# A two-layer sequence kernel: the FFN's gate and up projections by Strassen's seven products

## The chip, the cores and the metric

The kernel runs on one core of one Trainium2 chip. The metric is device time in microseconds, here the median of three runs. Profiles come from one further execution of the same program. Engines are named as in the profile: PE (TensorE's matmuls), PEld (its weight loads), DVE (VectorE), ACT (ScalarE), POOL (GpSimd) and SP (the queue that issues every DMA of this kernel).

## The reference, cut to what matters

Four blocks follow one another on `x` of shape (4, 512, 512), each with a layer norm ahead of it and a residual sum behind it: an HGRN layer (three projections, a scan over the sequence, a back projection), a gated FFN, causal attention with 16 heads, and a linear layer with a routed LoRA. The change concerns the second block, and the hand-over to it and from it:

```python
gate = jnp.einsum('bsd,hd->bsh', x, w_gate)      # D = 512 in, 2048 hidden
up = jnp.einsum('bsd,hd->bsh', x, w_up)
gated = jax.nn.silu(gate) * up
return jnp.einsum('bsh,dh->bsd', gated, w_down)
...
x = x + _L0_attn_ref(_layernorm(x, axis=-1), ...)
x = x + _L0_ffn_ref(_layernorm(x, axis=-1), L0_ffn_w_gate, L0_ffn_w_up, L0_ffn_w_down)
x = x + _L1_attn_ref(_layernorm(x, axis=-1), L1_attn_Wqkv, L1_attn_Wo)
```

## The kernel before, in words

There are B = 4 batch rows of L = 512 positions. Every fp32 operand is split into two fp16 tiles, a high part and the rest (`_h`, `_l`), and every product is three matmuls into one fp32 PSUM bank: high by high, high by rest, rest by high (`mm3`). ACT writes a high part (L678, L687, L769), DVE the rest (L909, L944, L1103). `project` makes a 128 x 512 tile of a projection out of four `mm3`, that is 12 matmuls of 512 columns; `back` makes 128 positions of a back projection in the same way.

Each engine has its own program in `build`, in an order written out by hand; semaphores tie the programs together. An engine works strictly through its own list, so a wait holds up everything behind it.

- **HGRN**, `hgrn_step(b)` for b = 0 to 3. PE makes twelve projections (forget, input and output gate, four tiles each) and then the back projection, chunk by chunk. For each tile ACT takes sigmoids out of PSUM, POOL multiplies two of them (`mix`, L1334), DVE scans (L1002) and makes `u`, `u_h` and `u_l` (L1014, L721, L1020) as the back projection's input. ACT squares the output gate (L716) and POOL sums the squares (`add_square`, L1339); a small fp32 matmul (L439) ahead of the third chunk turns that into the sums of squares, from which POOL makes `rms` by a power (L1352), by which DVE scales the back projection as it adds it to `x` (`update_block`, L974). PE's next step takes the same banks, so it waits for these sums (`x_new`).
- **Layer norms** between the scans: within step b the kernel normalises row b+1 for its own HGRN step (index `first_ln`) and row b-1, whose HGRN is over, for the FFN (index `second_ln`). Both go the same way: statistics on DVE, a power on POOL, `y_h` on ACT, `y_full` and `y_l` on DVE, and eight DMA transposes a row (`flip_y`) into `yT_h` and `yT_l`.
- **FFN**, `ffn_step(it)` for it = 0 to 15: four quarters of the hidden width, and in each the four rows. A step makes four gate and four up tiles of 128 x 512 by `project` (96 matmuls) and the back projection over the quarter (48 matmuls). ACT takes the silu, DVE the product with up, ACT and DVE split it. On each engine this is a loop; the last four steps also make the layer norm for attention.
- **Weights** arrive as fp32 chunks in two staging buffers (`later_chunk` on SP), 768 KB each and four to a quarter, and are split by ACT and DVE one chunk a step.
- **Attention**, `att_begin` and sixteen `att_step`, works on all engines at once; `att_begin` makes the first key and two query tiles on PE after the FFN's last back projection, and DVE rotates them (`rotate`, L1124 to L1126).

## Time and profile before

| | us |
|---|---|
| median of three runs | 1476.7 (1476.6 to 1477.04) |
| the profiled execution | 1475.06 |
| its span, first to last instruction | 1473.3 |
| PE busy in the span | 1410.5 (96%) |
| DVE, ACT, POOL busy | 858.3 (58%), 562.8 (38%), 528.8 (36%) |
| mean granted TensorE clock | 0.985 |

Times inside the span count from its first instruction. A matmul's duration in the profile runs from its start to the end of its pass through the array and overlaps the next one's; what a matmul costs in a stream is the distance from its start to the next start. Busy shares are means over the whole span, while the four blocks have different limits, so the stretches are read one by one.

### The profile page before, as it was taken

Reading aid. Unit: us, or ns where it says so; the run is one execution under the profiler, and the core shown is the slowest. Engines: PE = TensorE matmul, PEld = TensorE weight load, DVE = VectorE, ACT = ScalarE, POOL = GpSimd, SP = SyncE. Lnnn points to the kernel's source line nnn. Section 1 sums busy time; section 2 is a strip of 40 time slices with the busy share of each in tenths; the row PEclk is TensorE's granted clock in tenths of the full one; section 3 lists DMA queues with packets and bytes.
Section 4 is the critical chain, followed back from the end, with each engine's and each line's share of the span. In section 5 each row is a group of like instructions: output and inputs, shape, how many; then the busy total and the mean of one; then the engine's idle time right before and its main releaser. Section 6 shows DMA issues by size and latency. Waiting matters only on the chain.

```text
span 1473.3 us, 25804 instructions
## 1 busy us (share of the span) xinstructions
PE 1410.5 (96%) x9088; PEld 749.7 (51%) x9088; DVE 858.3 (58%) x1501; ACT 562.8 (38%) x1159; POOL 528.8 (36%) x422
## 2 busy tenths in 40 slices
PE   6899999999999999999889999999999999988889
PEld 3444444444444444444455565666666665645544
DVE  5888673323332332455767666666666666777674
ACT  4454432122222121222445455455455454544210
POOL 1232220000000000000566766766766667655260
PEclk9999999999999999999999999999999999999989
DMA  6232221001000001121275655656556556575522
GB/s 245 51 79 58 51 72 44 21 21 34 30 21 21 21 21 36 39 54 46 55 122 113 99 105 115 116 97 118 114 101 115 105 107 96 99 122 105 97 62 86
DMA packets 312395, 114.72 MB, mean 78 GB/s; under 512 B 302464, under 2 KB 302464, under 8 KB 312320
## 3 DMA queue, kind: packets, MB, share of 16 engines
q1 hardware_dynamic: 312320, 113.66, 36.8%
q8 instruction: 55, 0.90, 0.3%
q14 instruction: 20, 0.16, 0.0%
HBM read 34.97 MB, written 4.19 MB: 27 GB/s over the span
## 4 chain that ended last, share of the span: by engine, by line
PE 80%; issue 7%; DVE 6%; POOL 5%; ACT 3%; DMA 0%; SPq 0%; POOLq 0%; DVEq 0%; ACTq 0%
PE bank L352 26%; PE bank L354 26%; PE bank L353 26%; POOL r_cos L1358 1%; POOL p_hl L1378 1%; PE bank L495 1%; ACT p_e L794 1%; DVE stats L918 1%; POOL sig_i L1334 1%; DVE sig_o L1008 1%; POOL ao_hl L1384 1%; DVE y_l L944 1%; POOL w_l L1364 0%; ACT y_h L687 0%; DVE u L1014 0%
## 5 line engine op out<-in xcount | busy, mean ns | idle before, releaser
L352 PE MATMUL bank<-yT_h,w_h 128*128 128x512 f16 (+1 forms) x1040 | 395.9, 381 | 1.7 <-ACT yT_l L694 1.2
L354 PE MATMUL bank<-yT_h,w_l 128*128 128x512 f16 (+1 forms) x1040 | 395.7, 380 | 0.0
L353 PE MATMUL bank<-yT_l,w_h 128*128 128x512 f16 (+1 forms) x1040 | 395.7, 380 | 0.0
L1378 POOL TENSOR_TENSOR p_hl<-p_e,p_hl 128x512 f16<-128x512 f32 (+1 forms) x128 | 176.9, 1403 | 165.3 <-ACT p_hl L803 165.1
L1325 POOL TENSOR_TENSOR rstd<-var,minus_half 128x4 f32<-128x4 f32 x16 | 16.2, 1012 | 532.0 <-DVE var L926 531.9
L974 DVE SCALAR_TENSOR_TENSOR x<-bank,x 128x512 f32 (+1 forms) x128 | 88.2, 690 | 147.6 <-PE bank L354 147.5
L1098 DVE SCALAR_TENSOR_TENSOR gated<-bank,silu_g 128x512 f32<-128x512 f32 x64 | 44.2, 690 | 207.8 <-PE bank L354 207.5
L354 PEld LDWEIGHTS bank<-yT_h,w_l 128*128 128x128 f16 (+1 forms) x1040 | 102.1, 98 | 122.3 <-issue 1.8
L352 PEld LDWEIGHTS bank<-yT_h,w_h 128*128 128x128 f16 (+1 forms) x1040 | 102.0, 98 | 120.7 <-issue 7.2
L353 PEld LDWEIGHTS bank<-yT_l,w_h 128*128 128x128 f16 (+1 forms) x1040 | 102.0, 98 | 112.4 <-issue 1.5
L794 ACT ACTIVATE p_e<-bank,sneg 128x512 f32<-128x512 f32 (+3 forms) x256 | 131.2, 524 | 68.0 <-DVE sneg L1136 67.7
L765 ACT ACTIVATE silu_g<-bank 128x512 f32<-128x512 f32 x64 | 38.1, 595 | 284.6 <-PE bank L354 284.6
L783 ACT ACTIVATE w_h<-r_cos 128x512 f16<-128x512 f32 (+1 forms) x80 | 50.5, 631 | 248.2 <-POOL r_cos L1358 248.2
L1358 POOL TENSOR_TENSOR r_cos<-r_cos,r_sin 128x512 f32<-128x512 f32 x80 | 102.9, 1286 | 40.0 <-DVE r_sin L1126 40.0
L352 PE MATMUL bank<-w_h,pT 128*128 128x128 f16 x640 | 111.5, 220 | 1.8 <-DVE ao_n L1148 1.7
L352 PE MATMUL bank<-w_h,aoT 128*128 128x512 f16 x256 | 98.9, 386 | 14.4 <-issue 14.1
L353 PE MATMUL bank<-w_l,pT 128*128 128x128 f16 x640 | 111.4, 220 | 0.0
L354 PE MATMUL bank<-w_h,pT 128*128 128x128 f16 x640 | 111.4, 220 | 0.0
L1364 POOL TENSOR_TENSOR w_l<-r_cos,w_h 128x512 f16<-128x512 f32 (+1 forms) x80 | 92.5, 1156 | 52.3 <-ACT w_h L783 52.3
L1134 DVE TENSOR_REDUCE smax<-bank 128x1 f32<-128x512 f32 (+3 forms) x256 | 109.2, 481 | 1.7
L1124 DVE TENSOR_TENSOR r_cos<-bank,rope_c 128x512 f32<-128x512 f32 x80 | 55.1, 689 | 85.0 <-PE bank L354 76.8
L353 PE MATMUL bank<-w_l,aoT 128*128 128x512 f16 x256 | 98.8, 386 | 0.0
(122 smaller groups left out, 2763.3 us busy)
## 6 DMA issues: line engine op xcount, KB each, us to landing
stage<-w_in SPq DMA_DIRECT2D x21, 768.0 KB, 4.3
stage<-w_in SPq DMA_DIRECT2D x20, 640.0 KB, 4.9
x<-x_in SPq DMA_DIRECT2D x3, 1024.0 KB, 8.6
out<-x SPq DMA_DIRECT2D x3, 1024.0 KB, 4.3
pT<-p_hl SPq DMA_TRANSPOSE x128, 3.7
x<-x_in SPq DMA_DIRECT2D x4, 256.0 KB, 3.3
aoT<-ao_hl SPq DMA_TRANSPOSE x64, 3.5
out<-x SPq DMA_DIRECT2D x4, 256.0 KB, 2.1
```

The lines of the kernel that those rows point to most:

```text
L352: nc.tensor.matmul(dst, ah, bh, start=first, stop=False)
L353: nc.tensor.matmul(dst, ah, bl, start=False, stop=False)
L354: return nc.tensor.matmul(dst, al, bh, start=False, stop=last)
L783: nc.scalar.activation(dst, r_cos[:, half * L:(half + 1) * L], ACT.Copy).then_inc(rp_hi, 1)
L794: nc.scalar.activation(p_e[:, e + Q_OFF[qb]:e + Q_OFF[qb] + n], bank[bk][:, at:at + n], ACT.Exp, scale=SCORE, bias=sneg[:, o + qb:o + qb + 1],
L974: nc.vector.scalar_tensor_tensor(out=xb, in0=bank[banks[t]][:, :], scalar=scale, in1=xb, op0=ALU.mult, op1=ALU.add).then_inc(x_new, 1)
L1098: nc.vector.scalar_tensor_tensor(out=gated[:, j * L:(j + 1) * L], in0=bank[2 + j % 2][:, :], scalar=PROJ * S_G, in1=silu_g[:, s], op0=ALU. ...
L1124: nc.vector.tensor_tensor(r_cos[:, s], bank[bk][:, :], rope_c[:, :], ALU.mult)
L1134: nc.vector.reduce_max(smax[:, o + qb:o + qb + 1], bank[bk][:, at:at + (qb + 1) * P], AX.X).then_inc(s_max, 1)
L1358: nc.gpsimd.tensor_tensor(r_cos[:, s], r_cos[:, s], r_sin[:, s], ALU.add).then_inc(rp_sum, 1)
L1364: nc.gpsimd.tensor_tensor(lo, r_cos[:, s], hi, ALU.subtract).then_inc(rp_lo, 1)
L1378: nc.gpsimd.tensor_tensor(pair[:, :, 1, :], p_e[:, e + lo:e + hi].rearrange("p (k c) -> p k c", c=P), pair[:, :, 0, :], ALU.subtract).then ...
```

## The change: what it does, and the diff

Gate and up of one row and one quarter are each a 512 x 512 by 512 x 512 product. After the change each is split into 2 x 2 blocks of 256 and made as seven block products in place of eight (`strassen`). Of each weight block matrix seven 256 x 256 blocks are kept, three as they are and four as sums or differences; the same holds for the layer-normed rows. `PRODUCTS` lists the seven in order as weight block, row block and bank. A product is 2 halves of the output by 2 halves of the inner dimension by three matmuls, 12 in all, now of 256 columns, and fills one bank. Seven products go into four banks: banks 0, 1 and 3 are written a second time on top of the first. Before that, ACT has to copy out banks 0 and 1 (`keep`), and DVE has to have made the sums that read bank 3 (`gate_sums`, `up_sums`); PE waits for each.

What comes out is summed on DVE and POOL: four DVE sums and one POOL sum for a gate tile set, five DVE operations and one POOL sum for up, and the products silu by up are one on DVE (inside its sum) and three on POOL (`product`). Splits into high and rest stay on ACT and DVE, four of each.

PE's order inside the FFN becomes up(r), gate(r+1), down(r). Two sets of four banks take turns by row. All loops over the FFN's steps are written out. The first key and query tiles of attention stand ahead of the last down projection, and their rotations with them.

The FFN's rows have statistics, a power and a shift of their own (`fy_...`). ACT makes fp32 rows (two blocks of 128 positions at a time, in two pairs), ACT and DVE split three of four blocks as they are, POOL makes the four mixed blocks (`fy_mix_rows`), ACT and DVE split those, and SP flips them by eight transposes of 1024 or 768 columns a row. Row b-1's are placed in HGRN step b, those of row 3 in the FFN's first steps. Weight chunks are 512 KB, six to a quarter; four of them have blocks mixed by POOL (`mix_weights`), and the first quarter's are made at the ends of the HGRN steps. In the HGRN steps ACT squares the last output-gate tile ahead of `hi_u(2)` rather than behind it, and splits the next row's `y_h` in two halves around `sig_state(3)`.

```diff
+PRODUCTS = ((0, 1, 0), (3, 5, 1), (4, 4, 2), (5, 3, 3), (1, 2, 0), (6, 0, 1), (2, 6, 3))
...
+        FFN_BANKS = ((4, 5, 6, 7), (0, 1, 2, 3))
 @block.sync
+            for b in range(1, B):
                 if b < B - 1:
-                    flip_y(first_ln(b + 1), b + 1)
+                    early_chunk(FIRST_FFN + b + 1)
+                flip_fy(b - 1, 0)
+                if b < B - 1:
+                    flip_y(b + 1, b + 1)
...
+                flip_fy(b - 1, 1)
 @block.tensor
+            def strassen(i, z, b, w_slot, banks_free, kept_sem, sum_sem, w_reads, ready):
+                free = dict(zip(range(4), banks_free))
+                for j, jy, k in PRODUCTS:
+                    first = k in free
+                    if first:
+                        for sem_, count in free.pop(k):
+                            pe.wait_ge(sem_, count)
+                    elif k < 2:
+                        pe.wait_ge(kept_sem, 2 * i + k + 1)
                     else:
+                        pe.wait_ge(sum_sem, w_reads)
...
+                    for m in range(2):
+                        for c in range(2):
+                            wo, yc = w_slot + c * U_PART + j * HALF + m * P, slice(yo + c * HALF, yo + (c + 1) * HALF)
+                            last = mm3(bank[FFN_BANKS[z][k]][:, m * HALF:(m + 1) * HALF], cols(w_h, wo, P), cols(w_l, wo, P),
+                                       y_hi[:, yc], y_lo[:, yc], first and m == 0 and c == 0, m == 1 and c == 1 and (not first or k == 2), True)
+                    last.then_inc(ready, 1)
...
+            def down(q, r):
+                pe.wait_ge(gated_lo, 4 * i + 4)
...
+            def ffn_quarter(q):
+                for r in range(B):
+                    up(q, r)
+                    if r < B - 1:
+                        gate(q, r + 1)
+                    elif not (isinstance(q, int) and q == NQ - 1):
+                        gate(q + 1, 0)
+                    else:
+                        att_begin()
+                    down(q, r)
 @block.scalar, hgrn_step
+                    fy_row_pair(b - 1, 0)
+                    fy_hi_rows(b - 1, 0)
...
                 square_g(2)
+                square_g(3)
                 hi_u(2)
-                square_g(3)
+                if not first:
+                    if last:
+                        act.wait_ge(fy_flipped, 128 * 2)
+                        mixed_hi(FIRST_FFN + 2, 2 * U_PART)
+                    fy_hi_rows(b - 1, 1)
                 hi_u(3)
...
+                    fy_hi_mixed(b - 1, 1)
+                if b != 2:
+                    k = min(b, 2) if not last else 3
+                    mixed_hi(FIRST_FFN + k, k * U_PART)
 @block.vector, hgrn_step
+                if last:
+                    mixed_lo(FIRST_FFN + 2, 2 * U_PART)
+                if not first:
+                    fy_lo_rows(b - 1, 1)
                 lo_u(3)
                 dve.wait_ge(ms_ready, b + 1)
...
+                if not first:
+                    fy_lo_mixed(b - 1, 1)
                 dve.wait_ge(rms_done, b + 1)
 @block.vector, FFN
+                    up_sums(q, r)
...
+                    lo(q, r, 0)
+                    lo(q, r, 3)
...
+                        gate_sums(nq, nr, (0,))
+                    lo(q, r, 1)
+                        gate_sums(nq, nr, (1,))
+                    lo(q, r, 2)
+                        gate_sums(nq, nr, (2, 3))
...
+                    else:
+                        rotate(0, 0, 5)
+                        rotate(1, 1, 6)
+                        rotate(2, 0, 7)
...
+                        weights(q, (0, 0, 1, 3)[r])
+                    if final and r:
+                        ln_lo_part(N_ATT + r - 1, r - 1)
+                    update_x(X_FFN + NT * i, r, FFN_BANKS[r % 2], ...)
 @block.gpsimd, hgrn_step
                 mix(1)
+                    fy_mix_rows(b - 1, 0)
                 mix(2)
...
+                    fy_mix_rows(b - 1, 1)
                 pool.wait_ge(ms_out, b + 1)
                 nc.gpsimd.tensor_tensor(rms[:, :], ms[:, :], minus_half[:, :], ALU.pow).then_inc(rms_done, 1)
-                power(second_ln(b))
+                mix_weights(FIRST_FFN + b)
+                fy_power(b)
 @block.gpsimd, FFN
+                    nc.gpsimd.tensor_tensor(c22, c22, t5, ALU.add).then_inc(up_fix, 1)
+                    product(r, 3, c22, 2)
+                    product(r, 1, c12, 4)
+                    product(r, 2, u2, 5)
+                        gate_fixed(i + 1, r + 1)
...
+                        mix_weights(FIRST_FFN + 6 * (q + 1) + (0, 0, 1, 3)[r])
```

## Rows read from the trace of the kernel before

**Rows 1.** Busy time of each engine by stretch: late HGRN, FFN, hand-over to attention.
```profile
core 0: us, PE busy (x) PEld busy (x) DVE busy (x) ACT busy (x) POOL busy (x), PEclk, DMA share, GB/s
66.00:201.70 135.70, 131.25 (x613) 60.36 (x611) 104.54 (x179) 58.50 (x95) 42.22 (x29) 0.99 0.27 62
201.70:700.30 498.60, 498.60 (x2306) 225.27 (x2305) 186.39 (x291) 121.87 (x172) 4.03 (x4) 1.00 0.12 33
700.30:711.80 11.50, 7.93 (x38) 3.44 (x37) 9.44 (x20) 1.26 (x2) 4.89 (x5) 1.00 0.00 1
```

**Rows 2.** Timeline of PE (start us, duration us): FFN's matmuls 1 and 48, attention's first.
```profile
201.70 0.38 PE L352 MATMUL bank<-yT_h,w_h 128*128 128x512 f16 x1
...
211.84 0.38 PE L354 MATMUL bank<-yT_h,w_l 128*128 128x512 f16 x1
...
700.27 0.38 PE L352 MATMUL bank<-yT_h,w_h 128*128 128x512 f16 x1
```

**Rows 3.** Timeline of PE in attention: 30 matmuls of 128 columns, three of 256.
```profile
761.33 0.22 PE L352 MATMUL bank<-w_h,pT 128*128 128x128 f16 x1
...
763.00 0.38 PE L352 MATMUL bank<-yT_h,w_h 128*128 128x512 f16 x1
...
767.98 0.27 PE L352 MATMUL bank<-w_h 128*128 128x256 f16 x1
...
768.30 0.22 PE L495 MATMUL bank<-causal,ident 128*128 128x128 bf16 x1
```

**Rows 4.** Groups by line and shape (count, busy us, mean ns, idle before): weight loads.
```profile
L352 PEld LDWEIGHTS bank<-w_h,pT 128*128 128x128 f16 x640 | 63.0, 98 | 8.0 <-issue 2.3
```

**Rows 5.** Groups by line and shape on DVE, ACT and POOL: prices.
```profile
L974 DVE SCALAR_TENSOR_TENSOR x<-bank,x 128x512 f32 x104 | 71.8, 690 | 127.6 <-PE bank L354 127.6
L1103 DVE TENSOR_TENSOR gated_l<-gated,gated_h 128x512 f16<-128x512 f32 x64 | 43.7, 684 | 1.6
L909 DVE SCALAR_TENSOR_TENSOR w_l<-stage,w_h 128x1536 f16<-128x1536 f32 x9 | 15.7, 1752 | 3.3 <-ACT w_h L678 3.3
L769 ACT ACTIVATE gated_h<-gated 128x512 f16<-128x512 f32 x64 | 40.0, 624 | 37.8 <-DVE gated L1098 37.8
L678 ACT ACTIVATE w_h<-stage 128x1536 f16<-128x1536 f32 x9 | 13.2, 1473 | 7.4 <-DMA stage<-w_in 7.4
L1358 POOL TENSOR_TENSOR r_cos<-r_cos,r_sin 128x512 f32<-128x512 f32 x80 | 102.9, 1286 | 40.0 <-DVE r_sin L1126 40.0
```

**Rows 6.** Timelines of POOL and of DVE in HGRN step 2.
```profile
126.88 2.50 POOL L1334 TENSOR_TENSOR sig_i<-sig_i,sig_nf 128x512 f32<-128x512 f32 x1 [3.91 <-ACT sig_i L707]
137.24 1.41 POOL L1334 TENSOR_TENSOR sig_i<-sig_i,sig_nf 128x512 f32<-128x512 f32 x1 [0.42 <-ACT sig_i L707]
137.50 1.70 DVE L1020 TENSOR_TENSOR u_l<-u,u_h 128x512 f16<-128x512 f32 x1
```

**Rows 7.** Waits of PE over the span: us in total, times, longest.
```profile
PE bank L439 <- POOL g_sq L1339: 8.5, 3, 4.0
```

**Rows 8.** Timelines at the end of HGRN step 2, PE's and DVE's.
```profile
151.70 1.02 PE L439 MATMUL bank<-ones,g_sq 128*128 128x1 f32 x8 [2.23 <-POOL g_sq L1339]
152.03 0.68 DVE L1020 TENSOR_TENSOR u_l<-u,u_h 128x512 f16<-128x512 f32 x1
```

**Rows 9.** Busy time by stretch, as in rows 1, behind that wait.
```profile
154.00:156.50 2.50, 2.50 (x7) 0.90 (x6) 0.92 (x1) 0.00 (x0) 0.02 (x1) 0.50 0.23 38
```

**Rows 10.** Timelines at the hand-over: a layer norm's rest on DVE, scores, maxima.
```profile
673.08 0.16 DVE L932 SCALAR_TENSOR_TENSOR shift<-moments,rstd 128x4 f32<-128x4 f32 x1 [1.12 <-POOL rstd L1325]
...
676.85 1.28 DVE L944 TENSOR_TENSOR y_l<-y_full,y_h 128x512 f16<-128x512 f32 x2
...
711.77 0.39 PE L352 MATMUL bank<-w_h 128*128 128x512 f16 x1 [3.56 <-POOL w_l L1364]
717.19 1.68 DVE L1134 TENSOR_REDUCE smax<-bank 128x1 f32<-128x512 f32 x4
```

**Rows 11.** DMA issues of the page: count, us to landing.
```profile
yT_h<-y_h SPq DMA_TRANSPOSE x60, 2.5
```

More of the change, by code:

```diff
@@ new lines, in gate @@
+            def gate(q, r):
+                i = 4 * q + r
+                if isinstance(i, int) and i == 0:
+                    free = (((u_done, NC * B), (ms_out, B)),) + ((),) * 3
+                else:
+                    free = tuple(((x_new, X_FFN + NT * (i - 2) + k + 1),) for k in range(4))
+                if isinstance(q, int) and q == 0:
+                    pe.wait_ge(fy_flipped, 128 * (r + 1))
+                pe.wait_ge(w_lo, FIRST_FFN + 6 * q + 2)
+                strassen(i, r % 2, r, ring(3 * q), free, gate_kept, gate_sum, 4 * i + 2, gate_ready)
@@ L652, in _ @@
                 hgrn_step(b)
-            ffn_step(0)
-            with pe.Fori(1, NQ * B) as it:
-                ffn_step(it)
+            gate(0, 0)
+            for q in range(NQ):
+                ffn_quarter(q)
             pe.wait_ge(table_in, 16 * 5)
-            att_begin()
             att_step(0, prev=False)
@@ new lines, in keep_gate, with keep_up @@
+            def keep_gate(q, r, which):
+                i = 4 * q + r
+                if which == 0 and not (isinstance(i, int) and i < 2):
+                    act.wait_ge(up_fix, 4 * (i - 2) + 4)
+                keep(q, r, gate_ready, gate_kept, 1.0, which)
+            def keep_up(q, r, which):
+                i = 4 * q + r
+                if which == 0:
+                    act.wait_ge(gate_fix, i + 1)
+                    act.wait_ge(gate_sum, 4 * i + 4)
+                keep(q, r, up_ready, up_kept, PROJ * S_G, which)
@@ new lines, in hi, with weights_early @@
+            def hi(q, r, n):
+                i = 4 * q + r
+                sem_, count = {0: (up_sum, 5 * i + 3), 3: (up_fix, 4 * i + 2), 1: (up_fix, 4 * i + 3), 2: (up_fix, 4 * i + 4)}[n]
+                act.wait_ge(sem_, count)
+                nc.scalar.activation(gated_h[:, n * QUARTER:(n + 1) * QUARTER], gated[:, tile(r, n)], ACT.Copy).then_inc(gated_hi, 1)
+            def weights_early(q, r):
+                if r == 0:
+                    for c in range(2):
+                        split_hi(FIRST_FFN + 6 * q + 4 + c, ring(3 * q + 2) + c * CH_FFN, CH_FFN)
+                elif r == 3:
+                    weights(q, 2)
@@ new lines, in hgrn_step, with tile @@
+                for t in range(NT):
+                    if t:
+                        dve.wait_ge(x_new, NT * b + t)
+                    update_block(NT * b, b, t, HGRN_BANKS, rms[:, t:t + 1])
+                    if t:
+                        fy_stat_block(b, t - 1)
+                wait_alone(x_new, NT * b + NT, 0)
+                fy_stat_block(b, NT - 1)
+                fy_moments(b)
+                if b < 2:
+                    mixed_lo(FIRST_FFN + b, b * U_PART)
+            def tile(r, n):
+                return slice((r % 2 * 4 + n) * QUARTER, (r % 2 * 4 + n + 1) * QUARTER)
@@ L1344, in hgrn_step @@
                     add_square(1)
+                else:
+                    fy_mix_rows(b - 1, 0)
                 mix(2)
-                if not (isinstance(b, int) and b == B - 1):
-                    power(first_ln(b + 1))
+                if b < B - 1:
+                    power(b + 1)
                 mix(3)
```

565 lines of the change are left out of this document (397 added, 168 removed).

## The prediction

> **What bounds the kernel now.** I read busy time by stretch first. In the FFN's 498.6 us PE is busy all the time at the full granted clock (1.00, that is 2.4 GHz), DVE 37%, ACT 24%, POOL under 1%; ahead of it, in HGRN, PE is busy 131.25 of 135.7 us [rows 1]. So the FFN is worth what its matmuls cost, and DVE, ACT and POOL have room there. Next the timeline of PE for what a matmul costs in a stream: from the FFN's first matmul to its 48th are 47 starts in 10.14 us, 0.2157 us each for 512 columns [rows 2]. The FFN's 2304 matmuls make 497.0 us of the 498.57 between its first and attention's first [rows 2]; 1.6 us are small waits. In attention 30 matmuls of 128 columns follow each other in 1.67 us, 0.0557 us each, and three of 256 columns in 0.32 us, 0.107 us each by two-digit times [rows 3]. Each has a weight load of 0.098 us of its own [rows 4], longer than 0.0557: loads overlap each other and the matmuls, so a short matmul pays per column. That decides this case.
>
> **Gate and up on PE.** Before: 16 steps x 96 = 1536 matmuls x 0.2157 = 331.3 us. After: 16 x 2 products of tiles x 84 = 2688 matmuls of 256 columns. The line through 128 and 512 columns gives 0.1090 us at 256, beside the 0.107 measured on three. Bounds: half a 512-column matmul, 0.1079, from below; twice a 128-column one, 0.1114, from above. I take 0.1090, since the rows agree with a line: 293.0 us, a gain of **38.3** (bounds 41.3 and 31.9). The down projection keeps its 48 matmuls, 10.35 us a step. A step becomes 2 x 9.15 + 10.35 = 28.7 us on PE, from 31.1.
>
> The Trainium skill (TensorE: Matmul & The Clock Gate, Back-to-back issue gap) states for streams of load and matmul about 81 ns at 128 columns and 131 ns at 512; an estimate by its line, 98 ns at 256, would make gate and up 61 us slower. The trace disagrees at both ends, 55.7 and 215.7 ns [rows 2, 3], and the rows decide.
>
> **Can the other engines keep up in 28.7 us?** Prices: a DVE operation on 512 columns 0.69 us, and on 768 and 1024 columns 0.95 and 1.22 by the line from 512 to 1536; ACT 0.62, 0.84 and 1.05; POOL 1.29 on 512 columns [rows 5]. POOL on 256 columns is not in the trace: between half of that and all of it, I take 0.8. Per step DVE has 9 sums, 4 updates and 4 splits (11.7) and a quarter of the weights' 11.1: 14.5 us. ACT has 12 operations (7.5) and 2.4 of weights: 9.9. POOL has 5 operations (6.4) and 4 mixes (3.2): 9.6. All fit twice or more.
>
> The order matters more than the sums. Counted from the start of up, PE's products end every 1.31 us. The fifth and sixth (5.2, 6.5) wait for ACT's copies, ready at 2.1 and 3.4. The seventh (7.85) waits for DVE's second sum, which can start when the fourth product is out (5.4) and ends at 6.1: 1.7 us to spare. In gate, which runs from 9.15, a split stands ahead of that sum on DVE: first sum 14.0, split 14.7, second sum 15.4, against 17.0. The down projection at 18.3 waits for the last split, 16.1, or 17.4 if it has to stand behind one POOL operation. At a step's start DVE has the last update (0.9) and in two steps of four up to 2.4 us of weights ahead of its first sum at 4.1. Behind it on DVE stand gate's sums and the updates that free the banks, but those banks are wanted a whole product set later. So I cost the steady FFN at nothing beside its matmuls; cover gone, each set would pay what its second sum is late.
>
> **Contention.** A DVE split of 0.68 us took 1.70 where it started 0.26 us behind a POOL product, and a POOL product once took 2.50 in place of 1.27 to 1.29 [rows 5, 6]. The Trainium skill (SBUF — State Buffer, the diagram's reading) states that DVE with two SBUF inputs and GpSimd take one shared port pair in turn, each for a whole instruction; the trace agrees (1.70 us), and this speaks against the change, which gives POOL, idle in the FFN until now, work in every step. DVE's sums read PSUM, so what a POOL operation can hold up is the splits, by up to 1.3 us each. Those are inside the spare times above.
>
> **HGRN.** PE waits there three times for the summed squares, 8.5 us, the longest 4.0 [rows 7]; the wait in step 2 was 2.23 us, and behind it the clock was granted at half (0.50, 1.2 GHz) for 2.5 us and more [rows 8, 9]. Removed per step: the FFN norm's four `y_full` and four `y_l` on DVE (part of 5.0 us from shift to last `y_l` [rows 10]) and one 1.75 us weight split. Added: four `fy` splits (2 x 0.95 + 2 x 1.22 = 4.3) and 2.2 of mixed weights on DVE, even; on ACT 3.8 us of splits; on POOL 12 mixes, 9.6 us, where it was idle 31 us a step (135.7 less 42.2, over three) [rows 1]. Squaring the last tile ahead of `hi_u(2)` brings the sums about 1 us earlier in each of three steps: a gain of 1 to 1.5 us each, more if the clock then stays up. Against it, two things are queued in a worse place. `fy_lo_rows` (0.95) and its wait stand on DVE ahead of `lo_u(3)`, which was done at 152.7 for matmuls at about 155.2 (151.70, the small matmul's 0.9, twelve of 0.2157) [rows 8]: 2.5 us to spare, mostly used up with contention. And the four mixes behind it on POOL stand ahead of the `rms` power, and `fy_lo_mixed` ahead of the updates that give PE its banks: mixes 3.2, power 1.0, split 1.2 with an ACT split between, so the first update comes about 1 us later than PE's next forget tile wants it. I take -1.3 and +1.3 a step: **0** in sum, bounds -8 (waits and slow clock gone) and +8 (2.7 us a step lost).
>
> SP issues eight flips a row as before, of 896 columns on average rather than 512 (2.5 us to land now [rows 11], 4.4 scaled by columns, an estimate). `flip_y` for the next HGRN row stands behind `flip_fy`'s first half, whose data come earlier in the step; the FFN's rows have a step or more. Nothing.
>
> **FFN's first steps.** Row 3's rows have no scans to hide between. Up's first product needs the fourth weight chunk, whose DVE split stands behind gate's second sum: ready about 1 us late; in the first row DVE has two row splits and two weight splits (4.6 us) between up's and gate's sums, which makes gate's seventh product up to 1 us late. **+2**, bounds 0 and +5.
>
> **Hand-over.** Before, 36 matmuls (7.8 us) and 3.56 us of waiting stood between the last down projection and the first scores [rows 1, 10]. After, the 36 stand ahead of that projection, and the scores wait for row 3's last update. DVE has in those 10.35 us the rest of the rotations 2.1, a weight split 1.5 with 1.2 of waiting, a norm's rest 5.0 [rows 10], four updates and three statistics 4.8: it ends 4 to 5 us behind PE. That is a wait of 4 to 5 in place of 3.56, while the first maxima, 5.4 us behind the scores before [rows 10], come 2 us sooner behind them. **0**, bounds -2 and +2.
>
> **Sum.** -38.3 + 0 + 2 + 0 = -36.3 against the profiled execution's own 1475.06: 1438.8. The median of the runs is 1.6 above that execution: **1440**. Of this kernel a measurement can tell about 0.2% from no change.
>
> **Rivals.**
> 1. *Sums late at every set.* If POOL's holds add up in front of the second sums, each of 32 sets loses what exceeds 1.6 us; two holds of 1.3 lose 1 us, half of the sets 16: 1456. For it: rows 6. Against it: the sums themselves read PSUM, and only one split stands ahead of one of them. Chance 0.13.
> 2. *HGRN pays.* The +8 above and +5 in the first steps: 1451. For it: DVE was busy 104.5 of 135.7 us there [rows 1] and the spare 2.5 us is gone. Against it: the squares come sooner. Chance 0.12.
> 3. *HGRN gains.* Its waits and the half clock go: -8, 1432. Chance 0.08.
> 4. *Slower: POOL's chain ahead of the down projection.* Five POOL operations of a step follow each other; if each takes the 2.50 us of rows 6, the chain grows by 6.1 us a step and the last product comes that much later. With 2.2 us to spare at the down projection 3.9 us a step stall, 62 in sum: 1440 + 62 = 1502. It decides from 2.3 us of stall a step on (36.3 over 16). For it: DVE's splits do stand between POOL's products. Against it: DVE works 14.5 of 28.7 us and mostly out of PSUM, and 2.50 was seen where four SBUF operations of DVE stood in a row. Chance 0.04.
> 5. *Loads become the bound*, so that halving the columns gains nothing: were a 0.098 us load paid beside each matmul, 0.207 x 2688 = 556 us, and 1440 + 263 = 1703. Rows 3 and 4 exclude it at 128 columns in runs of 30; runs of 84 are not shown. Chance 0.01. The rule on the back-to-back gap (above) is the page's form of it.
> The forecast has 0.60; a smaller gain, spread thinly without an effect of 0.2% left, 0.02.
>
> The likeliest case alone: 1434 to 1448 (PE's price bounds and the small terms). Range: 1431 to 1457, which takes in rivals 1 to 3 for the most part and leaves out about 2 in 10. Faster: forecast and rivals 1 to 3, 0.93. Within 0.2%: 0.02. Slower: rivals 4 and 5, 0.05.
>
> **What the profile after would show.** Starts of 256-column matmuls 0.109 us apart, through whole sets; FFN from first gate matmul to attention's scores about 474 us (458.6 of sets and down, 7.8 of attention's tiles, 7 of waits), where it was 510.1; no wait of PE at the seventh product or the down projection beyond the first steps; the wait for the summed squares shorter than 8.5 us. Wrong would be: PE idle behind a DVE sum or a POOL product in each step (1, 4), PE idle at forget tiles of steps 1 to 3 (2), a pitch above 0.1114.

## The result, and the profile after

The changed kernel takes 1455.65 us (median of 4 runs, 1455.08 to 1455.85) where the kernel before, run beside it, takes 1476.65 (1475.07 to 1477.04): ratio 0.9859, 95% interval 0.9842 to 0.9876. That is faster, inside the range, but by 21 us and not by the 36 forecast: nearer to what rivals 1 and 2 gave (1456 and 1451) than to the forecast (1440). The profiled execution took 1455.08 us, with a span of 1452.9, 20.4 less than before.

Busy time by stretch, first of the kernel before, cut at the first matmul of HGRN steps 1, 2 and 3, the FFN's first and attention's first scores; then of the changed kernel, cut at the same five places (columns as in rows 1):

```profile
68.35:113.06 44.71, 42.49 (x202) 19.60 (x201) 37.06 (x66) 20.48 (x33) 13.94 (x10) 1.00 0.29 65
113.06:159.45 46.39, 44.16 (x201) 20.01 (x200) 37.05 (x66) 20.48 (x33) 13.96 (x10) 0.96 0.29 63
159.45:201.70 42.25, 42.25 (x202) 19.70 (x200) 28.86 (x47) 17.55 (x29) 14.32 (x9) 1.00 0.26 60
201.70:711.77 510.07, 506.50 (x2342) 228.68 (x2340) 195.82 (x310) 123.13 (x174) 8.88 (x9) 1.00 0.11 32
711.77:1473.30 761.53, 724.95 (x5916) 437.20 (x5916) 512.06 (x945) 348.77 (x847) 462.85 (x369) 0.98 0.55 104
```

```profile
68.89:117.05 48.16, 44.35 (x201) 20.15 (x200) 36.29 (x60) 23.05 (x38) 21.15 (x19) 0.96 0.24 52
117.05:167.14 50.09, 45.98 (x202) 20.91 (x200) 41.87 (x64) 23.88 (x38) 25.88 (x24) 0.93 0.37 69
167.14:209.74 42.60, 42.42 (x201) 19.60 (x200) 28.95 (x42) 20.29 (x33) 19.75 (x19) 1.00 0.26 56
209.74:690.64 480.90, 469.72 (x3494) 341.84 (x3493) 283.51 (x403) 168.30 (x254) 169.68 (x150) 1.00 0.14 39
690.64:1452.90 762.26, 722.09 (x5916) 435.92 (x5916) 516.34 (x953) 348.79 (x847) 463.54 (x369) 0.98 0.55 105
```

The FFN with its hand-over gains 29.2 (510.07 to 480.90), attention's own stretch loses 0.7, and HGRN loses 8.0: steps 1 and 2 lose 3.45 and 3.70, step 3 0.35, the start 0.54. Where DVE was busy 37.06 in step 1 it is busy 36.29: the loss there is not a longer list of work on that engine. In step 2 it is busy 41.87, 4.8 more than before (3.2 more in the execution of step 2 shown below).

Waits of PE between 60 and 260 us (total, times, longest; those of rows 7 were the only ones in HGRN before):

```profile
PE bank L504 <- DVE u_l L1279: 8.3, 3, 3.2
PE bank L417 <- DVE gated L1377: 3.0, 2, 2.0
PE bank L417 <- DVE u_l L1279: 3.0, 3, 1.6
PE bank L417 <- DVE w_l L1213: 1.6, 1, 1.6
PE bank L417 <- ACT kept L917: 1.3, 1, 1.3
```

L504 is the small matmul of the summed squares (L439 in [rows 7]). Its waits cost what they did, but now end with `u_l`, and back projection matmuls wait for `u_l` as well (2.8 of the 3.0 us in steps 1 and 2). From 250 to 680 us the same view is empty. The timeline shows step 2 and the FFN:

```profile
133.25 1.69 DVE L1261 TENSOR_TENSOR_SCAN state<-fgate,inject 128x512 f32<-128x512 f32 x1
133.93 1.53 POOL L1697 TENSOR_TENSOR fy_own<-fy_own 128x256 f32<-128x256 f32 x1
134.86 1.15 DVE L1267 TENSOR_TENSOR sig_o<-sig_o,state 128x512 f32<-128x512 f32 x1
151.81 1.50 ACT L823 ACTIVATE y_h<-x,shift,rstd 128x512 f16<-128x512 f32 x2
152.44 0.39 PE L417 MATMUL bank<-w_h,u_h 128*128 128x512 f16 x1 [1.55 <-DVE u_l L1279]
153.22 1.06 ACT L852 ACTIVATE g_sq<-bank 128x512 f32<-128x512 f32 x2
153.91 0.75 DVE L1273 SCALAR_TENSOR_TENSOR u<-bank,gnw_s,sig_o 128x512 f32<-128x512 f32 x1 [1.53 <-ACT g_sq L852]
157.76 1.87 PE L504 MATMUL bank<-ones,g_sq 128*128 128x1 f32 x8 [2.56 <-DVE u_l L1279]
...
209.74 0.27 PE L417 MATMUL bank<-yT_h,w_h 128*128 128x256 f16 x1
...
242.73 0.28 PE L417 MATMUL bank<-yx_all,w_h 128*128 128x256 f16 x1 [1.99 <-DVE gated L1377]
...
256.09 0.27 PE L417 MATMUL bank<-yT_h,w_h 128*128 128x256 f16 x1
...
284.79 0.27 PE L417 MATMUL bank<-yT_h,w_h 128*128 128x256 f16 x1
...
657.89 0.27 PE L417 MATMUL bank<-yT_h,w_h 128*128 128x256 f16 x1
```

From 256.09 to 284.79 is one FFN step, 28.70 us; from there 13 more end at 657.89, 401.80 for 14, all 28.70. The forecast's step was 28.7. The first step loses: three sets of seven products (9.17 each) and a down projection (10.36) should take from 209.74 to 247.61, and they end at 256.09, 8.5 later. In HGRN step 2 two things differ from the kernel before: a scan of 1.22 us takes 1.69, and the `sig_o` product of 0.67 takes 1.15, beside POOL's new mixing; and DVE stands idle 1.53 for a square of ACT that is queued behind half a norm row. The half clock of [rows 9] is longer (PEclk 0.93 in step 2, from 0.96) and now in step 1 too (0.96, from 1.00).

Part of step 2's figure is a chance of the clock. Of the five kernels whose steps 1 and 2 are the changed kernel's, three took 50.05 to 50.11 us for step 2, and two, with the same two waits of PE (within 0.03), 48.44 and 48.45. This is the row of one of the two, with two idle DVE operations in the FFN (below):

```profile
118.33:166.78 48.45, 44.35 (x201) 20.02 (x200) 40.23 (x63) 23.85 (x38) 24.22 (x23) 0.96 0.38 71
```

So 1.65 of the 3.70 us that step 2 loses is half clock that need not follow. Step 1 took 48.16 to 48.20 in all five.

Last the hand-over (for [rows 10]):

```profile
689.86 0.67 DVE L1233 SCALAR_TENSOR_TENSOR x<-bank,x 128x512 f32<-128x512 f32 x1
690.64 0.59 PE L417 MATMUL bank<-w_h 128*128 128x512 f16 x1 [5.29 <-issue]
694.23 0.58 SPq L307 DMA_DIRECT2D stage<-w_in  x1
698.37 1.27 ACT L775 ACTIVATE w_h<-stage 128x1280 f16<-128x1280 f32 x1 [3.00 <-DMA stage<-w_in]
699.67 1.49 DVE L1129 SCALAR_TENSOR_TENSOR w_l<-stage,w_h 128x1280 f16<-128x1280 f32 x1 [7.30 <-ACT w_h L775]
701.08 1.67 DVE L1483 TENSOR_REDUCE smax<-bank 128x1 f32<-128x512 f32 x4
```

The scores wait 5.29 us, close to the 4 to 5 worked out; the view names no releaser, but DVE's last update of row 3 ends at 690.53, just ahead of them. But the first maxima come 10.4 us behind the scores, not 3.4: a weight split stands ahead of them, and its load was issued only at 694.23, behind row 2's eight flips.

### The profile page after: what moved, and what is told of

It reads as the page before. It is cut to its first block, busy times and chain, and to the rows that moved or that the text cites. A ratio compares the mean times of both kernels' runs of the same rounds, so it can differ in the third digit from the quotient of the medians.

```text
span 1452.9 us, 26850 instructions
## 1 busy us (share of the span) xinstructions
PE 1375.4 (95%) x10240; PEld 862.5 (59%) x10240; DVE 953.0 (66%) x1589; ACT 617.1 (42%) x1252; POOL 715.8 (49%) x598
## 3 DMA queue, kind: packets, MB, share of 16 engines
q1 hardware_dynamic: 325760, 116.80, 38.5%
q8 instruction: 80, 1.31, 0.4%
## 4 chain that ended last, share of the span: by engine, by line
PE 75%; DVE 9%; issue 6%; POOL 5%; ACT 4%; DMA 1%; SPq 1%; POOLq 0%; DVEq 0%; ACTq 0%
PE bank L417 25%; PE bank L419 24%; PE bank L418 24%; POOL p_hl L1799 1%; POOL r_cos L1779 1%; ACT y_h L823 1%; DVE sig_o L1267 1%; PE bank L589 1%; ACT p_e L1020 1%; DMA stage<-w_in 1%; DVE y_l L1164 1%; DVE stats L1138 1%; POOL ao_hl L1805 1%; POOL sig_i L1708 1%; DVE x L1233 1%
## 5 line engine op out<-in xcount | busy, mean ns | idle before, releaser
L417 PE MATMUL bank<-yT_h,w_h 128*128 128x512 f16 (+2 forms) x1040 | 342.2, 329 | 4.6 <-DVE w_l L1213 1.6
L418 PE MATMUL bank<-yT_l,w_h 128*128 128x512 f16 (+2 forms) x1040 | 342.0, 329 | 0.0
L419 PE MATMUL bank<-yT_h,w_l 128*128 128x512 f16 (+2 forms) x1040 | 341.5, 328 | 0.0
L1233 DVE SCALAR_TENSOR_TENSOR x<-bank,x 128x512 f32<-128x512 f32 (+1 forms) x128 | 87.2, 687 | 102.9 <-PE bank L419 102.3
L419 PEld LDWEIGHTS bank<-yT_h,w_l 128*128 128x128 f16 x1040 | 102.3, 98 | 69.5 <-issue 2.7
L417 PEld LDWEIGHTS bank<-yT_h,w_h 128*128 128x128 f16 x1040 | 102.3, 98 | 67.9 <-issue 2.5
L418 PEld LDWEIGHTS bank<-yT_l,w_h 128*128 128x128 f16 x1040 | 102.2, 98 | 61.2 <-issue 1.9
L417 PE MATMUL bank<-yx_all,w_h 128*128 128x256 f16 x384 | 105.1, 274 | 3.0 <-DVE gated L1377 3.0
L419 PE MATMUL bank<-yx_all,w_l 128*128 128x256 f16 x384 | 105.2, 274 | 0.0
L418 PE MATMUL bank<-yx_all,w_h 128*128 128x256 f16 x384 | 105.1, 274 | 0.0
L1752 POOL TENSOR_TENSOR summed<-summed,kept 128x512 f32<-128x512 f32 x16 | 20.3, 1270 | 163.4 <-DVE summed L1391 163.4
```

The costliest lines, as they stand in the source:

```text
L417: nc.tensor.matmul(dst, ah, bh, start=first, stop=False, skip_group_check=shared)
L418: nc.tensor.matmul(dst, ah, bl, start=False, stop=False, skip_group_check=shared)
L419: return nc.tensor.matmul(dst, al, bh, start=False, stop=last, skip_group_check=shared)
L1233: nc.vector.scalar_tensor_tensor(out=xb, in0=bank[banks[t]][:, :], scalar=scale, in1=xb, op0=ALU.mult, op1=ALU.add).then_inc(x_new, 1)
L1752: nc.gpsimd.tensor_tensor(c22, c22, t5, ALU.add).then_inc(up_fix, 1)
```

## Experiments

Theory after the result: the price of the matmuls and the steady FFN are as forecast, and the 15 us missing are orders in three places: the chain to `u_l` in HGRN (8), the FFN's first step (6.5 beyond the 2 allowed), the hand-over. Rivals: short matmuls cost more than their columns; in HGRN POOL's mixing is to blame, by contention and by its queue; or there is simply too much work there, whatever its order.

**Short matmuls alone.** Before's kernel, gate and up by two half-width matmuls each:

```diff
-                        wo, yo = w_off + k * stride, b * (NC * L) + k * L
-                        i = mm3(bank[bk][:, :], ..., cols(yT_h, yo, L), cols(yT_l, yo, L), ...)
+                    for n in range(2):   # outside the loop over k
+                        wo, yo = w_off + k * stride, b * (NC * L) + k * L + n * (L // 2)
+                        i = mm3(bank[bk][:, n * (L // 2):(n + 1) * (L // 2)], ..., cols(yT_h, yo, L // 2), ...)
```

> The kernel before, with each 512-column matmul of the gate and up projections cut into two of 256 columns on the same weights: 3072 short matmuls in place of 1536, nothing else changed, so Strassen's saving is absent and only the price of short matmuls is seen. Theory (a short matmul pays per column, its 0.098 us weight load is hidden): 3072 x 0.1090 = 334.8 us for 331.3, so the time from the FFN's first matmul to attention's first scores goes from 510.1 to 513.6, and the kernel's by +3.5 us (bounds 0 to +10.9). Rival (the load is paid beside each matmul once they are short): 3072 x 0.207 = 636, +305 us.

One run: 1484.04 us beside 1475.94 (median of 7), +8.1. Timeline of PE, first matmul of a step, of its down projection, of the next step:

```profile
296.55 0.28 PE L352 MATMUL bank<-yT_h,w_h 128*128 x1
...
317.79 0.38 PE L352 MATMUL bank<-w_h,gated_h 128*128 x1
...
328.21 0.28 PE L352 MATMUL bank<-yT_h,w_h 128*128 x1
```

192 matmuls take 21.24 us, 0.1106 each: inside the bounds, above 0.1090. The excess is in the first dozen behind a down projection, whose starts stand 0.10 to 0.16 apart; later ones are 0.109. In the changed kernel 168 take 18.34, 0.1092. The load is not paid; this rival falls.

**Slack in the steady FFN.** Two, then five, idle DVE operations (their result is used by nothing) ahead of gate's second sum:

```diff
                     lo(q, r, 1)
+                    if more and q >= 1:
+                        for _ in range(5):   # in the other run 2
+                            ...   # each waits for the one before it
+                            nc.vector.tensor_tensor(spare, bank[FFN_BANKS[nr % 2][2]], rope_c, ALU.mult)
                     if more:
                         gate_sums(nq, nr, (1,))
```

> The changed kernel, with two more VectorE operations of 512 columns from PSUM (0.69 us each, their result used by nothing) ahead of gate's second sum, in the 11 gate products of quarters 1 to 3 that have one ahead of a down projection. Theory (the second sum has 1.6 us to spare in a steady FFN step): 1.4 us fit, a step stays at 28.70 us, no wait of TensorE at gate's seventh product, total unchanged within 1.5 us. Rival (the sums are already on the edge): each 0.1 us of lateness shows, up to 11 x 1.4 = 15 us more.

> The changed kernel, with five such operations at the same 11 places: 3.45 us and the little waits between them, against 1.6 us to spare. Theory: TensorE waits 1.85 to 2.1 us at gate's seventh product in each of 11 steps, the down projection behind it loses nothing more, +20 to +24 us, and more (to +45) if a wait of this length brings the half clock with it. Rival (there is far more room than the order counted says): no wait, no change.

With two: 1456.5 us (one run), steps still 28.70, and no wait of PE from 250 to 680 us. With five: 1479.31, and 11 waits, of which two:

```profile
422.09 0.28 PE L419 MATMUL bank<-yx_all,w_h 128*128 128x256 f16 x1 [1.55 <-DVE gated L1379]
...
452.52 0.28 PE L419 MATMUL bank<-yx_all,w_h 128*128 128x256 f16 x1 [1.56 <-DVE gated L1379]
```

They are 30.43 apart, 1.73 more than a step; 1.73 x 11 = 19.0 us, against 20 to 24; 4.7 more of the total are attention's (766.97 us), which the edit leaves alone. So the slack counted from the order of the lists, 1.6 us, was right to some tenths. No half clock followed these waits.

**The squares' place on ACT.**

```diff
                     fy_row_pair(b - 1, 1)
+                square_g(2)
+                square_g(3)
+                if not first:
                     hi_u(1)
                 sig_state(3)
                 ...
-                square_g(2)
-                square_g(3)
                 hi_u(2)
```

> The changed kernel, with ScalarE's squares of tiles 2 and 3 moved ahead of the copy of the second u tile, the third sigmoid and half a norm row. Theory (VectorE's chain to the last u tiles is late because make_u of the third tile waits 1.53 us for a square that stands too far back on ScalarE): in HGRN steps 1 and 2 that wait goes, the wait ahead of the small matmul falls from 2.57 and 2.56 to about 1, and where it is short enough the half clock behind it (1.4 and 2.5 us) goes too: 1455.7 becomes 1447.5 to 1452.5. Rival (what makes the chain late is VectorE held up beside GpSimd's new mixing): the waits stay within 0.4 us and the time at 1455 to 1457.

No gain in sum: 1455.76 us (4 runs, 1453.97 to 1456.87), ratio to before 0.9863, 0.9845 to 0.9881. Step 1 fell to 45.45, step 2 only to 49.47: the small matmul no longer waits in either, but PE waits for `u_l` one chunk earlier, and longer:

```profile
106.82 0.39 PE L417 MATMUL bank<-w_h,u_h 128*128 128x512 f16 x1 [2.74 <-DVE u_l L1280]
...
153.77 0.61 PE L417 MATMUL bank<-w_h,u_h 128*128 128x512 f16 x1 [3.63 <-DVE u_l L1280]
```

The matmul behind the second already runs at half the clock (0.61 beside 0.39). The copies of `u` now stand behind the squares, so the wait moved ahead. In the profiled execution step 1's gain of 2.7 stands beside 1.35 us lost ahead of step 1 and 1.77 in attention, where nothing was changed. The theory in this form falls for step 2.

**POOL's mixing thinned.** The views of `fy_mix_rows` and `mix_weights` cut from 256 to 16 columns for rows 0 to 2 and the first quarter:

```diff
-                b12, b22, b11, b21 = (fy_tiles(b)[2][:, n * HALF:(n + 1) * HALF] for n in range(4))
+                b12, b22, b11, b21 = (fy_tiles(b)[2][:, n * HALF:n * HALF + (HALF if b == B - 1 else 16)] for n in range(4))
```

> The changed kernel, with GpSimd's mixing in HGRN cut to 16 of 256 columns for rows 0 to 2 and for the first quarter's weights: it leaves most of the mixed operands out, and everything else stands where it stood. Theory (the loss in HGRN is an order on ScalarE and VectorE, not GpSimd's added work): steps 1 and 2 (48.16 and 50.09 us) shorten by at most 0.5 each. Rival (contention and GpSimd's queue are the loss): both go back to 44.7 and 46.4 or less, -3.5 us each, -7 in all.

1449.56 us (one run): steps 1 and 2 are 45.58 and 47.28, 2.6 and 2.8 shorter, much nearer the rival's 3.5 than the theory's 0.5; of step 2's 2.8, 1.65 is the half clock that two unaltered kernels were spared as well. Waits of PE, 66 to 260 us:

```profile
PE bank L504 <- DVE u_l L1279: 5.1, 2, 2.6
...
PE bank L417 <- DVE u_l L1279: 0.7, 2, 0.3
```

This divides the loss. The waits of the back projection for `u_l` (1.24 and 1.55) fall to 0.33 and 0.34: they are POOL's, through scans and products held up (the scan above takes 1.27 here, the `sig_o` product 0.66, together 0.91 less, which is what step 1's wait lost). The waits of the small matmul stay at 2.56 each: they are not the mixing's, and the next run puts them down to the order. The half clock behind step 1's is gone. From the FFN's start to the scores it saves 4.0 too, of which 1.7 are a half clock that did not follow.

**The chain put first.** On DVE, in steps 1 and 2, `make_u`, `lo_u` ahead of the norm's splits; on ACT the squares and the copies of `u` ahead of `ln_hi_part`; on POOL `rms` ahead of `fy_mix_rows(b - 1, 1)`, and DVE's `fy_lo_mixed` behind the updates. DVE's part, cut:

```diff
                 scan(3)
+                make_u(1)
                 silu_state(2)
-                ln_lo_block(n, 0)
-                make_u(1)
-                ln_lo_block(n, 1)
-                ln_full_block(n, b + 1, 2)
-                lo_u(1)
                 make_u(2)
+                lo_u(1)
+                ln_lo_block(n, 0)
+                ln_lo_block(n, 1)
+                lo_u(2)
                 ...
```

> The changed kernel, with the chain to the u tiles put first in HGRN steps 1 and 2: the squares and the u copies ahead of the norm's rest on ScalarE, make_u and u's splits ahead of the norm's splits on VectorE, the rows' second half behind them, the rms power ahead of the mixing on GpSimd. Theory (order of the chain): all four waits of steps 1 and 2 (1.24, 2.57, 1.55, 2.56) and the half clock behind them (3.9 us) go, unless the next row's norm becomes late in their place; steps 1 and 2 take 42.5 to 45 us each in place of 48.16 and 50.09, 8 to 12 us less, 1444 to 1448. Rival (VectorE has simply too much work in a step with the splits of the FFN's rows in it): what the waits for u lose comes back as waits for the next row or for the updates' banks, and steps 1 and 2 stay above 47 us each, 1452 to 1456.

1454.82 us (4 runs, 1453.92 to 1456.13), ratio 0.9852, 0.9834 to 0.987. Steps 1 and 2: 47.13 and 49.41, and all three times lie where the rival put them. All waits for `u` are gone there, and others stand in their place:

```profile
104.49 1.19 SPq L331 DMA_TRANSPOSE yT_h<-y_h  x1
...
116.12 0.39 PE L417 MATMUL bank<-yT_h,w_h 128*128 128x512 f16 x1 [3.95 <-DMA yT_l<-y_l]
165.53 0.61 PE L417 MATMUL bank<-yT_h,w_h 128*128 128x512 f16 x1 [4.52 <-DMA yT_l<-y_l]
```

Eight flips follow each other 1.31 us apart, so the first norm split sets the next step's start: its lateness cost as much as the other waits.

**`rms` ahead of the mixing, and nothing else but DVE's mixed split behind the updates.**

```diff
@block.vector
-                    fy_lo_mixed(b - 1, 1)
                 dve.wait_ge(rms_done, b + 1)
                 ...
                 fy_moments(b)
+                if not first:
+                    fy_lo_mixed(b - 1, 1)
@block.gpsimd
-                fy_mix_rows(b - 1, 1)
                 pool.wait_ge(ms_out, b + 1)
                 nc.gpsimd.tensor_tensor(rms[:, :], ms[:, :], minus_half[:, :], ALU.pow).then_inc(rms_done, 1)
+                fy_mix_rows(b - 1, 1)
```

> The changed kernel, with the rms power ahead of the second half of the mixing on GpSimd, and the mixed half's split behind the updates on VectorE, in HGRN steps 1 to 3. Theory (the late power costs nothing in steps 1 and 2, where TensorE never waits for an update; in step 3 it makes VectorE 4 us late for gate's first sums): steps 1 and 2 within 0.5 us of 48.16 and 50.09; from the FFN's first matmul to attention's scores 478 to 479.5 in place of 480.9, the wait of 1.05 us at gate's seventh product gone; total -1.5 to -3 us. Rival (prediction's own term: the first update came 1 us later than the next forget tile wants it): -1.3 a step, -4 in HGRN alone.

1453.18 us (one run). Step 1 took 48.19 and step 2 48.53 (its waits 0.1 less, its half clock 1.5), FFN to scores 476.67: 4.2 less. The wait of 1.05 is gone, those of 1.27 and 1.58 are 0.61 and 0.87 (2.4 together), and the half clock (1.7) did not follow that of 1.99. So the prediction's "+1.3" a step for a late update was no cost in steps 1 and 2; the late power shows only where DVE goes on to gate's sums.

**The first steps' order.** On ACT, `mixed_hi` of the fourth weight behind gate's two copies; on ACT and DVE, `weights_early` behind the last split:

```diff
                 keep_gate(0, 0, 1)
+                mixed_hi(FIRST_FFN + 3, 3 * U_PART)
...
                     lo(q, r, 3)
-                    if begin:
-                        weights_early(q, r)
...
                     lo(q, r, 2)
+                    if begin:
+                        weights_early(q, r)
```

> The changed kernel, with the order of the FFN's first steps altered: ScalarE's half of the fourth mixed weight behind gate's two copies, the first quarter's down weights behind the last split and copies on both engines. Theory (the 8.5 us lost in the first row's steps are four waits and the half clock behind the last, each behind a weight split that could stand later): the waits of 1.27 and 1.99 go with the half clock's 1.9, those of 1.05 and 1.58 stay; the stretch from the FFN's first matmul to the scores 475.5 to 477.5 in place of 480.9, total -3.5 to -5.5 us. Rival (VectorE and GpSimd have too much to do there whatever the order): the waits move to the fourth weight and the down weights, under 1.5 us gained.

1458.1 us (one run), FFN to scores 479.6. The rival holds: waits of 2.49 (gate's sum), 1.59 (fourth weight) and 2.35 (the down weights, at the down projection) stand where those of 1.27, 1.05, 1.58 and 1.99 stood.

**The hand-over's order.**

```diff
@block.sync
+                if b == B - 2:
+                    later_chunk(FIRST_ATT_CHUNK + 2 + b, CH_ATT)   # ahead of the flips
                 if b < B - 1:
                     flip_y(N_ATT + b, b)
@block.scalar
+                    rope_hi(2, 0, ...)                 # ahead of ln_hi_part
@block.vector
-                    ln_lo_part(N_ATT + r - 1, r - 1)   # r = 3: now behind update_x
                     update_x(...)
...
                 maxima(G, 0)
                 rotate(T, 0, 0)
+                if not prev:
+                    next_chunk(-1)                     # was in att_begin
@block.gpsimd
+            rope_add(2, 0); query_lo(2, 0, 1)
             power(N_ATT + B - 1)
```

> The changed kernel with the hand-over alone put in another order: row 3's last update ahead of row 2's norm splits on VectorE, the first maxima ahead of the next attention weights' split, that split's load ahead of row 2's eight flips on the DMA queue, and the last rotation ahead of the norm's power on GpSimd. Theory (the scores wait 5.29 us for the update that stands behind 4.6 us of norm work, and the first maxima came no sooner behind them because a weight split whose load was issued at 694.23, behind the flips, stands ahead of them): the scores start about 4 us sooner, FFN to scores 476 to 477.5 in place of 480.9; the first exponentials, 702.99 now, start by 695; 6 to 9 us off the whole, of which up to 4 may be hidden by the slower clock's luck in attention. Rival (what is saved at the scores is lost at attention's second row, whose weights and flips are late instead): under 2 us off.

1444.69 us (one run), the largest gain of one edit. The lines that answer to the last fence of the changed kernel:

```profile
678.20 0.33 SPq L307 DMA_DIRECT2D stage<-w_in  x1
682.26 0.38 PE L420 MATMUL bank<-w_h 128*128 128x512 f16 x1 [0.83 <-issue]
688.58 1.68 DVE L1488 TENSOR_REDUCE smax<-bank 128x1 f32<-128x512 f32 x4
```

Of the 10.4 us of span, 6.1 are from the FFN's start to the scores (4.5 the shorter wait, 1.7 a half clock that did not follow the 1.99 wait), 2.0 in attention, 2.25 ahead of the FFN, where nothing was changed: 1.65 of them in step 2, where the half clock happened to be shorter. Only the 4.5 are shown to be the order's. Attention's gain did not come again: it took 763.35 to 763.42 us in the three later kernels with this order, and PE was idle there for 37.78 to 39.50 us in the four with it, 37.87 to 40.17 in the eight without.

**All at once.** The chain with earlier norm splits and the next row's flips ahead of the FFN rows'; the fourth weight and the down weights split right behind gate's copies; the hand-over. What it has beyond the edits above:

```diff
@block.sync
+                if b < B - 1:
+                    flip_y(b + 1, b + 1)
                 flip_fy(b - 1, 0)
-                if b < B - 1:
-                    flip_y(b + 1, b + 1)
@block.scalar, @block.vector: ffn_begin
+                weights_early(0, 0)
```

> All that the runs point to in one kernel: the chain to the u tiles first in HGRN steps 1 and 2 but with each norm split ahead of the flip that waits for it, and the next row's flips ahead of the FFN rows' flips on the DMA queue; the rms power ahead of the mixing; in the FFN's first steps the fourth weight and the down weights split right behind gate's copies; the hand-over as above. Theory: steps 1 and 2 take 43.5 to 46 us (48.16 and 50.09), no wait for flips above 1 us; the FFN's first steps lose 2 to 5 us in place of 8.5; the scores 4 us sooner; in sum 15 to 24 us off the changed kernel: 1432 to 1441, about the forecast's 1440. Rival (the losses are work, not order, and each comes back at the next wait): 1448 to 1456.

A miss: 1467.82 us (5 runs, 1464.31 to 1468.87), ratio 0.9935, 0.9912 to 0.9957. Its timeline:

```profile
116.30 1.31 SPq L349 DMA_TRANSPOSE yx_all<-w_l  x1
119.21 0.84 ACT L809 ACTIVATE w_h<-fy_own 128x768 f16<-128x768 f32 x1 [10.61 <-DMA yx_all<-w_l]
121.77 0.61 PE L420 MATMUL bank<-yT_h,w_h 128*128 128x512 f16 x1 [5.53 <-DVE x L1250]
...
237.63 1.06 ACT L778 ACTIVATE w_h<-stage 128x1024 f16<-128x1024 f32 x1 [8.67 <-DMA stage<-w_in]
240.74 0.37 PE L420 MATMUL bank<-yT_h,w_h 128*128 128x256 f16 x1 [8.86 <-ACT gated L954]
```

Both new orders ran into SP's queue. The FFN row's second half goes into the tiles that the first half's flips read; with these late, ACT waits 10.61, DVE behind it, and PE for the update. And the second down chunk's load stands behind flips of row 3, so ACT waits 8.67 ahead of the silu.

**The hand-over with `rms` first, and with the chain.** The first is two edits shown above; the second keeps the chain, moves the norm's first split ahead of `silu_state(2)`, and leaves the flips as in the changed kernel.

> The changed kernel with the hand-over's order and the rms power ahead of the second half of the mixing, and nothing else. Theory (the two gains are at different stages and add): the first steps lose about 4.3 us in place of 8.5, the scores start at most 1 us behind the last down projection: FFN to scores 470 to 472 in place of 480.9, HGRN as it was (209 +- 1.5), total 1438 to 1443. Rival (the slower clock gives part back in attention): 1443 to 1448.

> The same, and in HGRN steps 1 and 2 the chain to the u tiles first, with each norm split ahead of the flip that waits for it, and the flips in the changed kernel's own order. Theory: without the late norm split the flips of the next row start right behind the FFN rows' flips, 2.5 us sooner than in the run where they were the new wait, and steps 1 and 2 take 44 to 46.5 us each in place of 48.2 and 48.5 to 50.1; total 1432 to 1439. Rival (a step's queues are full whatever the order: the FFN rows' flips ahead of the next row's end at the same time as before): 47 to 49 us a step, no gain on the run beside it.

The first: 1446.19 us (4 runs, 1444.68 to 1448.37), ratio 0.9794, 0.977 to 0.9817; FFN to scores 473.87, with a half clock behind the 1.99 wait again, and attention 763.4: its rival. The second: 1442.3 (4 runs, 1441.89 to 1445.03), ratio 0.9772, 0.9749 to 0.9795. It beats both kernels, and the run beside it by 3.9 us, but misses the 1432 to 1439 expected; of its stretches, cut as above, HGRN steps 1 and 2 and the FFN:

```profile
68.87:113.97 45.10, 42.58 (x202) 19.50 (x200) 37.60 (x63) 21.53 (x35) 20.79 (x17) 1.00 0.26 56
113.97:161.81 47.84, 44.28 (x200) 19.93 (x201) 38.06 (x62) 24.30 (x39) 25.65 (x24) 0.96 0.36 72
...
204.69:676.85 472.16, 467.86 (x3493) 341.21 (x3492) 277.19 (x393) 165.90 (x251) 173.28 (x152) 1.00 0.15 39
```

Step 1 gives back 3.06 of its 3.45; step 2, where PE still waits 3.40 for `u_l`, 2.25 of 3.70, and only 0.6 beside the 48.45 of the kernels with the shorter half clock. The expected 44 to 46.5 holds for the first alone; the second lies at the rival's 47 to 49. In sum it is 2.3 us above the forecast's 1440.

## Why the prediction was right and wrong

- **Gate and up on PE, -38.3: right.** A step went from 31.15 (20.73 and 10.42) to 28.70 (18.34 and 10.36): 2.39 x 16 = 38.2 for gate and up, 39.2 with the down projection. The Trainium skill's line (TensorE: Matmul & The Clock Gate, Back-to-back issue gap), 98 ns at 256 columns as an estimate, stands against 109 here; the trace disagrees with it at this width too, and columns decide.
- **Steady FFN, nothing: right.** No wait from 250 to 680 us; the 1.6 us of slack was confirmed from both sides. Rivals 1, 4 and 5 fall.
- **HGRN, 0 with bounds -8 and +8: the step that failed most; it cost 8.0, the bound.** (In the five kernels with this HGRN the FFN starts 5.8 to 8.3 us later than before, so some 2 us of it are chance.) "Squaring the last tile ahead of `hi_u(2)` brings the sums about 1 us earlier" failed: POOL's last sum of step 2 ended 38.5 us into the step before (149.94 + 1.62 less 113.06) and 39.5 after (155.29 + 1.26 less 117.05), since the squares still stand behind half a norm row. Sooner sums would not have helped either: the small matmul stands behind the wait for the third `u` chunk, and what ends last there is `u_l`. The price named as +1.3 (updates behind the mixing) cost nothing in steps 1 and 2. Nor did the spare time at the last `u_l`, called "mostly used up", run out: in step 2 that tile is done at 161.16 for matmuls at 164.55, 3.4 us to spare. PE waits for the second and the third `u_l` (1.24 and 2.57 in step 1, 1.55 and 2.56 in step 2), whose chain the prediction did not time, and for the half clock behind them. POOL's mixing is 2.6 us of step 1's loss, 0.9 by a wait and 1.7 by the half clock behind it, and 1.2 by a wait in step 2; reordering the chain gave back about as much in step 1, and the two overlap. The Trainium skill (SBUF — State Buffer, SBUF: two separate sides, the reading of the diagram) has a DVE operation with two SBUF inputs and a GpSimd operation that reads SBUF take a shared pair of ports in turn. The scan's 1.69 beside mixing and 1.27 without agree; how the two engines share was not tested.
- **FFN's first steps, +2: mis-sized, 8.5.** The two waits named were there and longer (1.58 at up's first product, 1.99 at the second gate's seventh). Two were not foreseen: 1.27 at the first gate's fifth product (the fourth weight ahead of the copies on ACT) and 1.05 at its seventh, where DVE comes late from HGRN step 3; nor was a half clock of 1.7 behind the last (the run with two late operations, with the same four waits and the full clock, is that much shorter). With step 3's `rms` ahead of the mixing 2.4 us of these waits go.
- **Hand-over, 0: mis-sized, +3 to +5.** The wait was as worked out (5.29, 1.7 more than before's 3.56); the 2 us expected back were not there, because the maxima's place on DVE was read behind the scores and not behind the weight split, whose load the flips delay. From the windows, time in attention in which PE is not busy rose from 36.58 to 40.17 us (37.87 to 40.17 in the eight kernels with the changed kernel's order there); that only 0.7 shows is luck, PE's busy time being 2.86 less for the same 5916 matmuls, which took 722.1 to 727.5 us in all these kernels.

Rival 1's 1456 is the nearest number by luck alone, since its waits at every set are not there. Rival 2 (1451) is right in its two losses, though not in its sign: it named PE idle at forget tiles of steps 1 to 3, and no such wait is in the list. That the time lies inside the range is owed to the room left for these two, not to the forecast.

That order and not the amount of work is the cause is shown for the wait at the scores (5.29 to 0.83 in the four kernels with the other order, at the same work). In HGRN step 1 either cure alone, less mixing (2.6 of 3.45) or another order with the mixing in full (3.06), gives most of it back, 1.7 of it each time the half clock, so the loss is the two together. For step 2 and the FFN's first step it stays open whether an order exists that loses nothing: each one tried left a third or more, or moved it to another wait.

## What to carry to other kernels

A saving in matmuls on a bound engine arrives in full where the slack of each sum, counted from the engines' lists, is positive; here it could be counted to some tenths of a us. What was lost was lost at the stage's edges, where no pipeline is running: write out there, for each engine and for the DMA queue, what stands ahead of the one thing that PE wants next. A queue of flips or loads is such a list too; moving work on an engine without moving its transfers, or the reverse, only exchanges one wait for another.

## What the hardware showed

The same wait of 1.99 us ahead of gate's seventh product, with the matmuls around it unchanged, came in ten of these kernels; behind it the clock was granted at half (1.2 GHz) for a time in four of them, and at full in six. Busy time of PE behind it, first of the changed kernel, then of the one with the hand-over's order (column PEclk):

```profile
242.70:245.90 3.20, 3.17 (x15) 2.00 (x16) 1.74 (x3) 1.15 (x2) 1.65 (x1) 0.55 0.82 319
```

```profile
240.50:243.70 3.20, 3.20 (x21) 2.06 (x22) 1.83 (x3) 1.50 (x3) 1.65 (x1) 1.00 0.88 326
```

So a wait's length alone did not decide, and 1.7 us of a single execution may hang on it, as 1.65 did in HGRN step 2. Attention took 762.3 to 767.0 us in the eight kernels with the changed kernel's order there. POOL took 0.73 us for 256 fp32 columns where the estimate was 0.8.
